# A ring of adjacency loads on Trainium2: from the ninth place on, two loads of 1 MB become one transfer of 2 MB

## The chip, the cores and the metric

The kernel runs on all eight cores of one Trainium2 chip. No core talks to another; each computes 512 rows of the output. The metric is the device time in microseconds of the slowest core. A core has TensorE (PE in the profile, its weight loads PEld), VectorE (DVE), ScalarE (ACT), GpSimd (POOL) and SyncE (SP), and 16 DMA engines that bring data from HBM to SBUF.

## What is computed

The reference, cut to what matters (N = 4096, C = 128, all float32):

```python
x_spec = jnp.einsum('nk,nc->kc', adj, x)                 # adj: 4096 x 4096, x: 4096 x 128
coefs = jnp.exp(-evals * jnp.clip(t[0], 1e-08, None))[:, None]
out = jnp.einsum('nk,kc->nc', adj, coefs * x_spec)
result = layernorm(x + out)                              # over the last axis
```

So adj is read once for the first product and, for each core's own 512 rows, used again in the second.

## The kernel before

Each core reads the whole of adj (64 MB) once, its rows rolled so that the core's own rows come first. adj is cut into nine blocks of columns (256, seven times 512, 256 wide) and into 64 loads of 1 MB, each 128 partitions by 2048 numbers, so 8 KB for a partition. In HBM the partitions of a load stand one behind another, with 512 bytes (`PAD`) between them. `ORDER` is the order in which loads are issued and used. A position in `ORDER` is called a place number here, `at`, from 0 to 63. From place 25 on, load and place number are the same.

**The ring.** SBUF holds eight loads, `raw[:, at % RAW]` with `RAW = 8`. SP issues every load (L369 in the profile, printed on the code as the `sp.dma_start(raw...)` call). From place 8 on it first waits until the load that stood there eight places ago has been used: until DVE has made `a_lo` of its last chunk (L358), and, if that load holds the core's own rows of a block, until PE has transposed them (`turned`, L361). These own loads stand at places 0, 1, 3, 5, 32 and 40, so the second wait is ahead of places 8, 9, 11, 13, 40 and 48. For blocks 6, 7 and 8 the transposed rows come from HBM instead (`adj_turned`, L353); the one of block 6 is issued right behind the load at place 48.

**A chunk.** A load has two chunks of 1024 columns (load 0 three, load 63 four smaller ones), 131 in all. ACT rounds a chunk to `a_hi` (L405); it is the only reader that waits for the landing. DVE computes `a_lo = raw - a_hi` (L491). PE multiplies it by the two parts of x: matmuls `x_hi`, `x_lo` by `a_hi` (L580, L581), which need `a_hi` alone, and after them `x_hi` by `a_lo` (L584). A chunk in a block 512 wide has four matmuls of the first kind and two of the second. There are seven buffers of each part (`SPLIT`). The programs of ACT and DVE are written so that they handle chunk c + 4 (`AHEAD`) where PE handles chunk c.

**Beside the chunks** a plan (`plan()`) gives each engine, at fixed chunks, the transposes of own rows (L613), their rounding into `at_hi` and `at_lo` (ACT L417, DVE L496), the copying, turning and scaling of the finished y of a block (L430, L623, DVE L514, ACT L437, DVE L521) and the second product (L630, L631, L634). After the last chunk come the rest of the second product and the layernorm.

**Landing.** Each place of the ring has a semaphore, `raw_loaded[at % RAW]`. `loaded(load, start)` gives ACT the semaphore and the count that say that its load has landed. Each transfer adds 16.

Of the kernel before, what the change touches and what calls it, by code (L numbers as in the profile page):

```python
# [25 lines left out]
P = 128  # L26
PAD = 128
N = 4096
C = 128
# [4 lines left out]
LOAD = 2048  # L34
# [5 lines left out]
LOADS = N * N // (P * LOAD)  # L40
RAW = 8
# [11 lines left out]
FIRST_KT = [s // P for s in STARTS] + [KT]  # L53
# [6 lines left out]
def own_load(b):  # L60
    return FIRST_LOAD[b] + OWN_AT[b]
# [8 lines left out]
GIVEN = [6, 7, LAST]  # L70
# [6 lines left out]

ORDER = [0, own_load(1), 1, own_load(2), 2, own_load(3), 3]
ORDER += [load for load in range(FIRST_LOAD[1], LOADS) if load not in ORDER]


PIECE_TABLE = []
# [5 lines left out]
X_PIECES = [(0, 4), (4, 8), (8, 16), (16, 24), (24, 32)]  # L88
X_AHEAD_OF = [(0, 0), (0, LOAD // 2), (1, 0), (2, 0), (3, 0)]
# [4 lines left out]
CHUNKS_OF = {}  # L94
# [7 lines left out]
def block_of_load(load):  # L102
    return max(b for b in range(BLOCKS) if FIRST_LOAD[b] <= load)
# [36 lines left out]
def plan():  # L140

    beside = {name: {} for name in ("turn", "park", "evict", "copy_y", "turn_y", "scale", "high", "low", "second")}

    def add(name, c, what):
        beside[name].setdefault(c, []).append(what)

    for b in range(BLOCKS):
        after, tiles = END[b], WIDTHS[b] // P
        own = CHUNKS_OF[own_load(b)][0]
        for j in range(tiles):  # L150
            kt = FIRST_KT[b] + j
            if b == 0:
                add("turn", CHUNKS_OF[0][-1], kt)
                add("evict", own + j, kt)
            elif b in EARLY:
                add("turn", own + 1 + j, kt)
                add("park" if b in PARKED else "evict", own + j, kt)
            elif b not in GIVEN:
                add("turn", own + 2 + j, kt)
            if b >= 1 and (b in PARKED or b not in EARLY):  # L160
                at_end = CHUNKS - AHEAD + (kt - FIRST_KT[AT_END[0]]) // 2
                add("evict", at_end if b in AT_END else END[b - 1] + 13 + j, kt)
        if b == LAST:
            continue

        copy, turn, scale, second = (-1, 3, 1, 7) if b == 0 else (2, 3, 5, 8) if b == LAST - 1 else (0, 5, 4, 11)
        add("copy_y", after + copy, b)
        add("turn_y", after + turn, b)
        add("scale", after + scale, b)
        add("high", after + scale + 1, b)  # L170
        add("low", after + scale + 1, b)
        for j in range(tiles):
            if b < LAST - 1 or j < 1:
                add("second", after + second + j, FIRST_KT[b] + j)
    return beside


def heat_layernorm(nc, x, adj, adj_turned, evals, t, out):
    beside = plan()

    with ExitStack() as ctx:
        def sb(name, shape, dt=F32):
            return ctx.enter_context(nc.sbuf_tensor(name, shape, dt))
# [4 lines left out]
        def sem(name):  # L188
            return ctx.enter_context(nc.semaphore(name))

        raw = sb("raw", [P, RAW, LOAD])
# [34 lines left out]
        raw_loaded = [sem(f"raw_loaded{k}") for k in range(RAW)]  # L226
        first_loaded = [sem(f"first_loaded{k}") for k in range(2)]
        last_loaded = [sem(f"last_loaded{k}") for k in range(4)]
        x_loaded = [sem(f"x_loaded{k}") for k in range(len(X_PIECES))]
# [15 lines left out]
        a_lo_ready = sem("a_lo_ready")  # L245
        chunk_done = sem("chunk_done")
        turned = sem("turned")
# [65 lines left out]
        def piece(flat, start, end):  # L313

            return flat[P * start:P * end].rearrange("(p c) -> p c", p=P)

        def padded_piece(load, start, size):

            place = P * start + P * PAD * (start // size)
            return adj[load, place:place + P * (size + PAD)].rearrange("(p c) -> p c", p=P)[:, :size]  # L320
# [4 lines left out]
        def loaded(load, start):  # L325

            if load == 0:
                return first_loaded[start * 2 // LOAD], 16
            if load == LOADS - 1:
                return last_loaded[start * 4 // LOAD], 16  # L330
            at = ORDER.index(load)

            return raw_loaded[at % RAW], 16 * sum(at % RAW == k % RAW for k in range(1, at + 1))

        def spectrum(parts, kt):
            b = block_of_kt(kt)
# [8 lines left out]
        @block.sync  # L345
        def _(sp):
            def load_turned(b):
                if b in ASIDE_BEFORE:

                    sp.wait_ge(at_lo_ready, FIRST_KT[ASIDE_BEFORE[b] + 1])  # L350
                width = OWN * WIDTHS[b] // P
                k = GIVEN.index(b)
                sp.dma_start(aside[:, ASIDE_OF[b], :width], adj_turned[k][:, :width]).then_inc(turned_loaded[k], 16)  # L353

            for at, number in enumerate(ORDER):
                if at >= RAW:
                    left = ORDER[at - RAW]
                    sp.wait_ge(a_lo_ready, CHUNKS_OF[left][-1] + 1)  # L358
                    b = block_of_load(left)
                    if left == own_load(b) and b not in GIVEN:  # L360
                        sp.wait_ge(turned, FIRST_KT[b + 1])  # L361
                for load, start, size in PIECE_TABLE:
                    if load != number:
                        continue
                    if (load, start) in X_AHEAD_OF:
                        k = X_AHEAD_OF.index((load, start))
                        first, end = X_PIECES[k]
                        sp.dma_start(x_raw(first, end), piece(x, first * C, end * C)).then_inc(x_loaded[k], 16)  # L368
                    sp.dma_start(raw[:, at % RAW, start:start + size], padded_piece(load, start, size)  # L369
                                 ).then_inc(loaded(load, start)[0], 16)  # L370
                b = block_of_load(number)
                if b in GIVEN and b not in AT_END and number == own_load(b):
                    load_turned(b)
            for b in AT_END:
                load_turned(b)

            sp.wait_ge(rows_ready_dve, OT // 2)
            sp.dma_start(out[:, OT // 2:], out_sb[:, OT // 2:]).then_inc(out_stored, 16)
            sp.wait_ge(out_stored, 32)
# [9 lines left out]
        def _(act):  # L389
# [10 lines left out]
            def split_high(c):  # L400
                act.wait_ge(*loaded(*CHUNK_TABLE[c][:2]))
                if c >= SPLIT:

                    act.wait_ge(chunk_done, c - SPLIT + 1)
                act.activation(split_chunk(a_hi, c), raw_chunk(c), ACT.Copy).then_inc(a_hi_ready, 1)  # L405
# [259 lines left out]
def build_program():  # L665
    nc = bass.Bass("TRN2", target_bir_lowering=False, num_devices=CORES)

    def dram(name, shape, kind):
        return nc.dram_tensor(name, shape, F32, kind=kind).ap()

    heat_layernorm(nc, dram("x", [P * NT * C], "ExternalInput"), dram("adj", [LOADS, P * (LOAD + 4 * PAD)], "ExternalInput"),
                   dram("adj_turned", [len(GIVEN), P, LOAD], "ExternalInput"),
                   dram("evals", [P, KT], "ExternalInput"), dram("t", [P, 1], "ExternalInput"),
                   dram("out", [P, OT, C], "ExternalOutput"))
    return nc
# [33 lines left out]
```

## Time and profile before

| | |
|---|---|
| time, median of 3 runs | 238.86 us (238.45 to 239.36) |
| profiled execution, core 3, the slowest: span | 236.5 us |
| around the span (238.86 less 236.5) | 2.4 us |
| spans of the eight cores | 234.9 to 236.5 us |
| PE, DVE, ACT busy | 220.5, 189.9, 164.5 us |
| transfers `raw<-adj` of 1 MB | 62, median 20.2 us from issue to landing |

The profile lists no time of its own for the profiled execution beyond its span, which runs from the first to the last instruction of the core. The median of the runs is 2.4 us above it. Busy time of PE comes from modelled ends of matmuls, so that a PE that is busy all the time is one that is always fed, and not necessarily one at its peak. All times below are from the start of the span.

### The profile page before, as it was taken

To read this page: it belongs to the slowest core of one execution; us is meant where nothing else is said; L and a number is where in the kernel's file an instruction comes from. 1 tells how busy PE (TensorE), PEld (TensorE's weight loads), DVE (VectorE), ACT (ScalarE), POOL (GpSimd) and SP (SyncE) were. 2 spreads that over 40 slices of the span, in tenths; PEclk is the share of its full clock that TensorE was granted. 3 is DMA by queue.
4 is the path that set the end of the run, shared out by engine and by line. 5 is a ranking of instruction groups with operands and counts; after the bars stand their busy time and mean duration, and the time that the engine had idled before them with its cause. 6 is when DMAs were issued, how large, how long until landed. Compare 5 with 4: busy or idle time off the path is not lost.

```text
span 236.5 us, 3851 instructions; the slowest of 8 cores (234.9 to 236.5 us)
## 1 busy us (share of the span) xinstructions
PE 220.5 (93%) x1102; PEld 184.2 (78%) x1102; DVE 189.9 (80%) x209; ACT 164.5 (70%) x204; POOL 0.7 (0%) x6
## 2 busy tenths in 40 slices
PE   4587879999999999999999999999999999999991
PEld 3565778888888888888888888888888888889960
DVE  1357998899778888998997996996786899879834
ACT  3366789868676769677976894896546987768612
POOL 1000000000000000000000000000000000000000
PEclk9999999999999999999999999999999999999997
DMA  5999999999999999999999999997999999999101
GB/s 148 263 328 342 326 351 333 328 345 341 338 349 341 339 327 334 333 348 331 344 339 341 324 339 338 334 337 267 301 331 327 342 345 353 333 340 344 67 0 44
DMA packets 11539, 72.35 MB, mean 306 GB/s; under 512 B 1536, under 2 KB 1792, under 8 KB 3328
## 3 DMA queue, kind: packets, MB, share of 16 engines
q1 hardware_dynamic: 11088, 71.96, 90.5%
q8 instruction: 10, 0.16, 0.3%
q10 hardware_dynamic: 432, 0.15, 0.2%
q14 instruction: 9, 0.07, 0.1%
HBM read 71.84 MB, written 0.26 MB: 305 GB/s over the span
## 4 chain that ended last, share of the span: by engine, by line
PE 85%; DMA 6%; DVE 2%; issue 2%; SPq 2%; ACT 1%; DVEq 0%; ACTq 0%
PE y_ps L580 17%; PE y_ps L581 17%; PE y_ps L584 17%; DMA raw<-adj 6%; PE turn_ps L580 6%; PE turn_ps L584 6%; PE turn_ps L581 6%; PE turn_ps L613 3%; PE o_ps L630 3%; PE o_ps L634 3%; PE o_ps L631 3%; PE yt_ps L623 2%; SPq L368 1%; ACT a_hi L405 1%; DVE a_lo L491 1%
## 5 line engine op out<-in xcount | busy, mean ns | idle before, releaser
L491 DVE TENSOR_TENSOR a_lo<-raw,a_hi 128x1024 fp32r<-128x1024 f32 (+1 forms) x131 | 152.0, 1196 | 28.1 <-ACT a_hi L405 26.9
L405 ACT ACTIVATE a_hi<-raw 128x1024 fp32r<-128x1024 f32 (+1 forms) x131 | 130.2, 1032 | 40.3 <-DMA raw<-adj 36.6
L580 PE MATMUL y_ps<-a_hi,x_hi 128*128 128x512 f32 (+1 forms) x224 | 80.8, 369 | 6.0 <-ACT a_hi L405 6.0
L581 PE MATMUL y_ps<-a_hi,x_lo 128*128 128x512 f32 (+1 forms) x224 | 79.0, 361 | 0.0
L584 PE MATMUL y_ps<-a_lo,x_hi 128*128 128x512 f32 (+1 forms) x224 | 60.6, 361 | 0.2
L580 PEld LDWEIGHTS y_ps<-a_hi,x_hi 128*128 128x128 f32 x224 | 42.7, 191 | 13.7 <-issue 7.5
L581 PEld LDWEIGHTS y_ps<-a_hi,x_lo 128*128 128x128 f32 x224 | 42.8, 191 | 6.2
L584 PEld LDWEIGHTS y_ps<-a_lo,x_hi 128*128 128x128 f32 x224 | 39.2, 190 | 7.4 <-issue 1.0
L580 PE MATMUL turn_ps<-a_hi,x_hi 128*128 128x512 f32 x64 | 25.5, 398 | 0.0
L581 PE MATMUL turn_ps<-a_hi,x_lo 128*128 128x512 f32 x64 | 25.0, 390 | 0.0
L584 PE MATMUL turn_ps<-a_lo,x_hi 128*128 128x512 f32 x64 | 19.7, 390 | 0.0
L437 ACT ACTIVATE s_hi<-ys_sb 128x512 fp32r<-128x512 f32 (+1 forms) x9 | 5.2, 583 | 15.7 <-DVE ys_sb L514 15.7
L613 PE MATMUL turn_ps<-ident,raw 128*128 128x128 f32 x88 | 13.1, 273 | 2.2 <-DVE at_lo L496 2.2
L584 PEld LDWEIGHTS turn_ps<-a_lo,x_hi 128*128 128x128 f32 x64 | 12.0, 188 | 2.6
L613 PEld LDWEIGHTS turn_ps<-ident,raw 128*128 128x128 f32 x88 | 10.4, 140 | 4.6 <-issue 2.8
L581 PEld LDWEIGHTS turn_ps<-a_hi,x_lo 128*128 128x128 f32 x64 | 12.0, 188 | 2.3
L580 PEld LDWEIGHTS turn_ps<-a_hi,x_hi 128*128 128x128 f32 x64 | 12.0, 188 | 2.3
L630 PE MATMUL o_ps<-at_hi,s_hi 128*128 128x512 f32 x32 | 13.2, 412 | 0.0
L496 DVE TENSOR_TENSOR at_lo<-aside,at_hi 128x512 fp32r<-128x512 f32 x18 | 12.0, 684 | 0.9 <-ACT at_hi L417 0.9
L631 PE MATMUL o_ps<-at_lo,s_hi 128*128 128x512 f32 x32 | 12.5, 391 | 0.0
L634 PE MATMUL o_ps<-at_hi,s_lo 128*128 128x512 f32 x32 | 12.2, 390 | 0.0
L417 ACT ACTIVATE at_hi<-aside 128x512 fp32r<-128x512 f32 x18 | 10.7, 617 | 1.8 <-DMA aside<-adj_turned 1.8
(49 smaller groups left out, 97.4 us busy)
## 6 DMA issues: line engine op xcount, KB each, us to landing
raw<-adj SPq DMA_DIRECT2D x62, 1024.0 KB, 20.2
aside<-adj_turned SPq DMA_DIRECT2D x2, 1024.0 KB, 16.1
raw<-adj SPq DMA_DIRECT2D x2, 512.0 KB, 7.4
aside<-x SPq DMA_DIRECT2D x2, 512.0 KB, 14.8
raw<-adj SPq DMA_DIRECT2D x4, 256.0 KB, 20.0
aside<-x SPq DMA_DIRECT2D x2, 256.0 KB, 5.4
ys_sb<-x SPq DMA_DIRECT2D x1, 512.0 KB, 23.7
aside<-adj_turned SPq DMA_DIRECT2D x1, 512.0 KB, 21.7
```

The source lines that it names most:

```text
L405: act.activation(split_chunk(a_hi, c), raw_chunk(c), ACT.Copy).then_inc(a_hi_ready, 1)
L417: act.activation(at_hi[:, kt % TURNED], turned_tile(kt), ACT.Copy).then_inc(at_hi_ready, 1)
L437: act.activation(s_hi[:, b % 2, :WIDTHS[b]], s_sb[:, :WIDTHS[b]], ACT.Copy).then_inc(s_hi_ready, 1)
L491: dve.tensor_tensor(split_chunk(a_lo, c), raw_chunk(c), split_chunk(a_hi, c).bitcast(F32), ALU.subtract).then_inc(a_lo_ready, 1)
L496: dve.tensor_tensor(at_lo[:, kt % TURNED], turned_tile(kt), at_hi[:, kt % TURNED].bitcast(F32), ALU.subtract).then_inc(at_lo_ready, 1)
L580: pe.matmul(y, x_hi[:, n], hi[:, columns], start=c == BEGIN[b] and i == 0, stop=False)
L581: pe.matmul(y, x_lo[:, n], hi[:, columns], start=False, stop=False)
L584: last = pe.matmul(y, x_hi[:, n], lo[:, columns], start=False, stop=c == END[b] - 1 and i == len(tiles) - 1)
L613: last = pe.transpose(turn_bank(kt)[:, u * P:(u + 1) * P], raw[:, place(own_load(b)), start:start + P], ident[:])
L630: pe.matmul(o_ps[:], spectrum(s_hi, kt), at_hi[:, kt % TURNED], start=False, stop=False)
L631: pe.matmul(o_ps[:], spectrum(s_hi, kt), at_lo[:, kt % TURNED], start=False, stop=False)
L634: pe.matmul(o_ps[:], spectrum(s_lo, kt), at_hi[:, kt % TURNED], start=False, stop=kt == KT - 1).then_inc(second_done, 1)
```

## The change

From place 8 to place 61 the loads are taken in pairs, 27 of them: (8, 9), (10, 11), to (60, 61). A new input, `adj_pairs`, holds for each pair and partition the 8 KB of the first load and the 8 KB of the second side by side, and 512 bytes of padding. One transfer brings 2 MB, in runs of 16 KB, into two neighbouring places of the ring. SP waits for both places before it issues it. The transfer adds 16 to the semaphore of the first place, and all chunks of both loads wait for that. Places 0 to 7, 62 and 63 are loaded as before. The bytes moved, and the work of ACT, DVE and PE, are the same. The load of `adj_turned` for block 6, which stood between the loads at 48 and 49, now comes behind the transfer of both.

```diff
+PAIRS = {at: (ORDER[at], ORDER[at + 1]) for at in range(RAW, LOADS - 2, 2)}
+SECOND = {second: first for first, second in PAIRS.values()}
...
             if load == LOADS - 1:
                 return last_loaded[start * 4 // LOAD], 16
-            at = ORDER.index(load)
-
-            return raw_loaded[at % RAW], 16 * sum(at % RAW == k % RAW for k in range(1, at + 1))
+            at = ORDER.index(SECOND.get(load, load))
+
+            return raw_loaded[at % RAW], 16 * sum(at % RAW == k % RAW for k in range(1, at + 1) if ORDER[k] not in SECOND)
...
+            def wait_for_place(at):
+                left = ORDER[at - RAW]
+                sp.wait_ge(a_lo_ready, CHUNKS_OF[left][-1] + 1)
+                b = block_of_load(left)
+                if left == own_load(b) and b not in GIVEN:
+                    sp.wait_ge(turned, FIRST_KT[b + 1])
+
             for at, number in enumerate(ORDER):
-                if at >= RAW:
-                    left = ORDER[at - RAW]
-                    sp.wait_ge(a_lo_ready, CHUNKS_OF[left][-1] + 1)
-                    b = block_of_load(left)
-                    if left == own_load(b) and b not in GIVEN:
-                        sp.wait_ge(turned, FIRST_KT[b + 1])
-                for load, start, size in PIECE_TABLE:
...
-                    sp.dma_start(raw[:, at % RAW, start:start + size], padded_piece(load, start, size)
-                                 ).then_inc(loaded(load, start)[0], 16)
+                if number not in SECOND:
+                    if at >= RAW:
+                        wait_for_place(at)
+                    if at in PAIRS:
+                        wait_for_place(at + 1)
+                        both = adj_pairs[(at - RAW) // 2].rearrange("(p c) -> p c", p=P)[:, :2 * LOAD]
+                        sp.dma_start(raw[:, at % RAW:at % RAW + 2].rearrange("p k c -> p (k c)"), both
+                                     ).then_inc(loaded(number, 0)[0], 16)
+                    else:
+                        for load, start, size in PIECE_TABLE:
...
                 b = block_of_load(number)
                 if b in GIVEN and b not in AT_END and number == own_load(b):
                     load_turned(b)
...
+        pairs = np.zeros((len(PAIRS), P, 2 * LOAD + PAD), adj.dtype)
+        for at, (first, second) in PAIRS.items():
+            pairs[(at - RAW) // 2, :, :LOAD] = loads[first]
+            pairs[(at - RAW) // 2, :, LOAD:2 * LOAD] = loads[second]
```

## Rows read from the trace of the kernel before

**Rows 1.** Page: the span; GB/s of the core in 40 equal slices

```profile
span 236.5 us, 3851 instructions; the slowest of 8 cores (234.9 to 236.5 us)
...
GB/s 148 263 328 342 326 351 333 328 345 341 338 349 341 339 327 334 333 348 331 344 339 341 324 339 338 334 337 267 301 331 327 342 345 353 333 340 344 67 0 44
```

**Rows 2.** Busy time by engine in two stretches, core 3

```profile
core 3: us, PE busy (x) PEld busy (x) DVE busy (x) ACT busy (x) POOL busy (x), PEclk, DMA share, GB/s
40.00:100.00 60.00, 60.00 (x290) 50.27 (x289) 51.27 (x50) 44.12 (x52) 0.00 (x0) 1.00 1.00 337
160.00:165.00 5.00, 5.00 (x24) 4.13 (x23) 3.12 (x4) 3.08 (x5) 0.00 (x0) 1.00 0.75 254
```

**Rows 3.** Waits, whole span: who waited, for whom, total, times, longest

```profile
ACT a_hi L405 <- DMA raw<-adj: 36.6, 38, 2.4
...
SPq L358 <- DVE a_lo L491: 108.0, 40, 5.0
SPq L361 <- PE turn_ps L613: 50.2, 6, 12.1
```

**Rows 4.** Waits of PE alone, 30 to 226

```profile
PE turn_ps L613 <- DVE at_lo L496: 1.4, 1, 1.4
```

**Rows 5.** Transfers to place 8, and to places 26 and 27: issue, us to landing

```profile
L369 SPq DMA_DIRECT2D raw<-adj x1: 328/328/328, 15.5 to 15.5; - x1
...
DMA to landing us min/median/max: 26.3/26.3/26.3
...
L369 SPq DMA_DIRECT2D raw<-adj x2: 328/328/328, 76.8 to 79.8; - x2
...
DMA to landing us min/median/max: 21.6/21.7/21.8
```

**Rows 6.** Timeline, core 3, places 26 and 27: start, length, instruction

```profile
101.49 2.01 ACT L405 ACTIVATE a_hi<-raw 128x1024 fp32r<-128x1024 f32 x2 [0.47 <-PE turn_ps L584]
...
102.15 0.62 PE L584 MATMUL turn_ps<-a_lo,x_hi 128*128 128x512 f32 x2
```

**Rows 7.** Timeline, core 3, place 51

```profile
180.38 2.01 ACT L405 ACTIVATE a_hi<-raw 128x1024 fp32r<-128x1024 f32 x2 [1.31 <-DMA raw<-adj]
...
181.54 2.36 DVE L491 TENSOR_TENSOR a_lo<-raw,a_hi 128x1024 fp32r<-128x1024 f32 x2 [0.96 <-ACT a_hi L405]
181.55 0.62 PE L584 MATMUL y_ps<-a_lo,x_hi 128*128 128x512 f32 x2
```

**Rows 8.** SP's wait at place 48, and issues at 47, 48

```profile
SPq L361 <- PE turn_ps L613: 12.1, 1, 12.1
...
L369 SPq DMA_DIRECT2D raw<-adj x1: 328/328/328, 142.4 to 142.4; - x1
...
DMA to landing us min/median/max: 20.1/20.1/20.1
...
L369 SPq DMA_DIRECT2D raw<-adj x1: 328/328/328, 159.3 to 159.3; - x1
...
DMA to landing us min/median/max: 7.1/7.1/7.1
```

**Rows 9.** The moved load of adj_turned: its issue, its first reader

```profile
159.71 0.38 SPq L353 DMA_DIRECT2D aside<-adj_turned  x1
...
185.47 0.61 ACT L417 ACTIVATE at_hi<-aside 128x512 fp32r<-128x512 f32 x1
```

**Rows 10.** Timeline, core 5, place 27; the span of core 5

```profile
100.89 0.70 PE L584 MATMUL turn_ps<-a_lo,x_hi 128*128 128x512 f32 x2
100.94 2.01 ACT L405 ACTIVATE a_hi<-raw 128x1024 fp32r<-128x1024 f32 x2 [0.57 <-DMA raw<-adj]
...
core 5: 235.4 us, clock 0.998
```

**Rows 11.** Timeline, core 5, place 59

```profile
204.51 2.01 ACT L405 ACTIVATE a_hi<-raw 128x1024 fp32r<-128x1024 f32 x2 [1.43 <-DMA raw<-adj]
...
205.37 0.62 PE L584 MATMUL y_ps<-a_lo,x_hi 128*128 128x512 f32 x2
```

More of the change, by code:

```diff
@@ L175, in plan, with heat_layernorm @@
     return beside
-def heat_layernorm(nc, x, adj, adj_turned, evals, t, out):
+def heat_layernorm(nc, x, adj, adj_pairs, adj_turned, evals, t, out):
     beside = plan()
@@ L353, in load_turned @@
                 sp.dma_start(aside[:, ASIDE_OF[b], :width], adj_turned[k][:, :width]).then_inc(turned_loaded[k], 16)
-            for at, number in enumerate(ORDER):
-                if at >= RAW:
-                    left = ORDER[at - RAW]
-                    sp.wait_ge(a_lo_ready, CHUNKS_OF[left][-1] + 1)
-                    b = block_of_load(left)
-                    if left == own_load(b) and b not in GIVEN:
-                        sp.wait_ge(turned, FIRST_KT[b + 1])
-                for load, start, size in PIECE_TABLE:
[L363 to L368, printed above, removed]
-                    sp.dma_start(raw[:, at % RAW, start:start + size], padded_piece(load, start, size)
-                                 ).then_inc(loaded(load, start)[0], 16)
+            def wait_for_place(at):
[4 more added lines that the diff above has]
+                    sp.wait_ge(turned, FIRST_KT[b + 1])
@@ new lines, in _ @@
+            for at, number in enumerate(ORDER):
+                if number not in SECOND:
[8 more added lines that the diff above has]
+                        for load, start, size in PIECE_TABLE:
+                            if load != number:
+                                continue
+                            if (load, start) in X_AHEAD_OF:
+                                k = X_AHEAD_OF.index((load, start))
+                                first, end = X_PIECES[k]
+                                sp.dma_start(x_raw(first, end), piece(x, first * C, end * C)).then_inc(x_loaded[k], 16)
+                            sp.dma_start(raw[:, at % RAW, start:start + size], padded_piece(load, start, size)
+                                         ).then_inc(loaded(load, start)[0], 16)
@@ L671, in build_program @@
     heat_layernorm(nc, dram("x", [P * NT * C], "ExternalInput"), dram("adj", [LOADS, P * (LOAD + 4 * PAD)], "ExternalInput"),
+                   dram("adj_pairs", [len(PAIRS), P * (2 * LOAD + PAD)], "ExternalInput"),
                    dram("adj_turned", [len(GIVEN), P, LOAD], "ExternalInput"),
@@ L701 @@
             pieces[load, place:place + P * (size + PAD)].reshape(P, size + PAD)[:, :size] = loads[load][:, start:start + size]
+        pairs = np.zeros((len(PAIRS), P, 2 * LOAD + PAD), adj.dtype)
+        for at, (first, second) in PAIRS.items():
+            pairs[(at - RAW) // 2, :, :LOAD] = loads[first]
+            pairs[(at - RAW) // 2, :, LOAD:2 * LOAD] = loads[second]
+        pairs = pairs.reshape(len(PAIRS), -1)
         turned = np.zeros((len(GIVEN), P, LOAD), adj.dtype)
@@ L705 @@
             turned[i, :, :OWN * WIDTHS[b] // P] = own.transpose(2, 1, 0).reshape(P, -1)
-        given.append({"x": mine, "adj": pieces, "adj_turned": turned, "evals": evals_by_tile, "t": t_everywhere})
+        given.append({"x": mine, "adj": pieces, "adj_pairs": pairs, "adj_turned": turned, "evals": evals_by_tile, "t": t_everywhere})
     results = run_bass_kernel_spmd(build_program(), given, core_ids=list(range(CORES))).results
```

## Prediction, made before the changed kernel was run

> **What bounds the kernel now.** I read the page first: a span of 236.5 us, and a stream from HBM that holds 324 to 353 GB/s from 18 us until it meets its one weak stretch near 160 us, and goes on to the end of the loads [rows 1]. So the DMA engines look like the bound. The stretches say that PE looks like it as well: from 40 to 100 us PE is busy for all 60 us and the DMA share is 1.00 [rows 2]. The waits decide between the two. ACT waits 36.6 us in 38 waits for landings [rows 3], but PE, for which ACT works, waits 1.4 us in all between 30 and 226 us [rows 4]. The reader is to see in this that ACT's waits cost nothing: between landing and PE there is a store of finished chunks, and it is never empty. PE sets the end and the stream runs beside it at nearly the same pace, with a margin of a few microseconds. Whatever eats more than this margin turns into idle PE time, and that is never won back, as PE has no idle time left to give up.
>
> The pace of the stream: the load of place 8 is issued at 15.5 and lands 26.3 us later, at 41.8; that of place 27 is issued at 79.8 and lands 21.6 later, at 101.4 [rows 5]. That is 19 loads in 59.6 us, 3.13 us for each MB. A transfer spends some 20 us in the queue, so six or seven are queued at any time.
>
> **What is removed and added.** 27 issues of SP fall away, 0.33 us each [rows 5], 8.9 us together. SP waits 158 us for places [rows 3], so this is worth nothing. Bytes and engine work stay the same.
>
> **The first load of each pair lands later.** Its chunks wait for the landing of both, so for the time at which the second one lands today: 3.13 us later than now. DVE too then meets four chunks in a burst. What it costs is the difference between the new time at which `a_lo` of the first chunk is ready and the time at which PE wants it. From ACT's start to DVE's start is 1.16 us (180.38 to 181.54), and two DVE passes take 2.36, one 1.2 [rows 7], so `a_lo` is there 2.4 us after ACT starts on the pair. The second and third chunk follow 1.2 us apart, PE takes 1.36 us or more for each, so the first chunk decides.
>
> I worked this difference out for each of the 27 pairs, taking as landing of the pair that of its second load today. Core 3's largest in the stretch up to place 47 is at (26, 27). ACT starts on 27 at 101.49, so `a_lo` of 26's first chunk would be ready at 101.49 + 2.4 = 103.9. PE starts on it at 102.15 today [rows 6]. PE has to stand still for 103.9 - 102.15, about 1.7 us. Smaller waits ahead of it are part of these 1.7 us and not added, since a PE that is already late by 1.1 finds 1.1 more margin at the next pair.
>
> **SP's wait for two places.** The first place of a pair now waits for the second: the pair is issued about 3 us later than its first load was, with 4 or 5 MB queued in front of it, which take over 12 us to flow. This hides it. The early places with a wait for `turned` also have cover: the pair (8, 9) is issued when place 9 is today, far ahead of the time at which its predecessors have landed.
>
> **The one place without cover is 48.** SP waits there 12.1 us for PE's transposes of place 40 and issues at 159.3; the load before it, issued at 142.4, lands at 142.4 + 20.1 = 162.5 [rows 8]. The stream has only 3.2 us of work queued, and that isn't enough: in 160 to 165 us the DMA share falls to 0.75, 254 GB/s [rows 2], as engines that finish early have nothing. This wait ends when PE has come to a certain chunk. If PE is 1.7 us late, the issue is 1.7 us late, and as the queue is drained already, every landing behind it is 1.7 us late too. So the margin that PE's lateness had bought is taken away again, and the pairs from 50 on are to be paid for anew. The largest on core 3 is (50, 51): ACT starts on 51 at 180.38, so `a_lo` of 50 would be ready at 182.8, and PE wants it at 181.55 [rows 7]: 1.2 us. Lower bound of this step: nothing (the drain hides the shift, and 1.2 is less than the 1.7 that PE is late anyway). Upper bound: all of it. I take the upper, since the row shows the queue already drained.
>
> **The moved load** of `adj_turned` was issued at 159.71 and now stands behind 49, one MB or 3.13 us later. Its first reader starts at 185.47 [rows 9]; issued with at most 3 MB in front, it lands over 10 us before that. No cost. The pair (48, 49) gets its bytes ahead of it, which is why its own lateness is none.
>
> **Tail.** The first product ends at about 226, and 62 and 63 stay single. The tail is unchanged.
>
> **Sum.** Core 3: 1.7 + 1.2 = 2.9 us, span 236.5 + 2.9 = 239.4. Another core could overtake it, so I did the same for core 5, at the other end: 100.94 + 2.4 = 103.3 against PE's 100.89, 2.4 us [rows 10]; at (58, 59) 204.51 + 2.4 = 206.9 against 205.37, 1.5 us [rows 11]; its span of 235.4 becomes 239.3. Two cores give the same end. The profiled span is 2.4 us under the median of the runs, so the time is 238.86 + 2.9 = 241.8 us.
>
> **What the larger transfer does to the rate** no row shows. The nearest are the slices between 18 and 160 us, 324 to 353 GB/s round 338 [rows 1, 2]: a pace 4% lower to 4% higher. I take no change for the forecast and keep both ends for the rivals.
>
> ACT waits for the full count of 16 of a transfer. The Trainium skill states the rule behind it (DMA: Bandwidth & Descriptors, section "Why a DMA increments its semaphore by 16 and not by 1"): only the full 16 means that all data has landed, and an intermediate value doesn't say which bytes have. By that rule nothing of the first load can be used early, and the delay above can't be avoided in part.
>
> **Rival A: the stream gets faster, and nothing is lost.** If runs of 16 KB let the DMA engines move more, landings come earlier. To erase the 1.7 us at place 27 the stream must win 1.7 in the 59.6 us since place 8, 2.9%, so 348 GB/s. On core 5 it must win 2.4, 4.0%. Slices of up to 353 GB/s speak for it; that the DMA share is 1.00 at 338 with 8 KB runs says that the engines, and not gaps between transfers, hold the pace, and fewer transfers don't help with that. Result: no change, 238.9. It can't be faster by much, as PE has no idle time to lose [rows 4]. Half of this gain would give a time near 240.
>
> The Trainium skill (same page, section "Measured (HBM→SBUF, 128 partitions, SWDGE, issued from GpSimd)") has a rule that speaks for this rival: larger transfers come nearer to the peak, 341 GB/s at 1 MB and 425 at 16 MB. The trace has 338 GB/s at 1 MB, which agrees; an estimate between the two figures of that page for 2 MB would be over the 348 that this rival needs, if transfers queued one behind another gained as single ones do.
>
> **Rival B: the delay at place 48 is made up.** The drain starts from the landing of the last loads and the engines that are slow today catch up. Then only the larger of the two waits counts: 1.7 us on core 3, 2.4 on core 5, whose span becomes 237.8: 1.3 us above 236.5, with core 3 at 238.2. Time 240.6. The drained queue speaks against it.
>
> **Rival C: a slower stream.** With 16 KB runs, or with fewer transfers queued, the pace falls by up to 4%: 2.4 us more at place 27, and 1.6 us more over the 13 loads behind 48. 241.8 + 4.0 = 245.8. Nothing speaks for it but that the rate is unmeasured.
>
> **That the runs aren't of 16 KB**, as the engines cut them again, changes nothing in the sum: the wait for both landings stays.
>
> **How the numbers follow.** Forecast 0.49, A in full 0.19, half of A or B 0.20, C 0.07, and 0.05 for a time below 237.7, for which I have no mechanism worked out beyond luck at place 48. Half a per cent, 1.2 us, is about what a measurement of this kernel can tell. Faster 0.05. Within half a per cent (237.7 to 240.1): A in full and a third of the halves, 0.25. Slower 0.70. The range holds the forecast with both ends of its second step and A: 238.5 to 244.0.
>
> **What would show it.** On the page, 27 transfers of `raw<-adj` of 2 MB and 8 of 1 MB where there are 62 of 1 MB now; ACT's waits for landings in half as many and twice as long pieces; PE with idle time of 1.7 to 2.5 us between 65 and 105 us, released by ACT or DVE, where it has none now; SP's issue at place 48 at about 161, a weak stretch of the stream about 1.7 us longer; a second idle stretch of PE of 1 to 1.5 us behind 175; and the last matmul of the first product at about 228.8. If the GB/s of the slices stand at 348 or above, rival A is right; if PE idles at (26, 27) but not behind 175, rival B. The prediction is wrong if PE stays fed all through.

## The result, and the profile after

The changed kernel takes 242.75 us, median of 4 runs (242.28 to 243.93), beside 238.87 (238.45 to 239.36) for the kernel before: 1.018 times as long, 95% interval 1.0147 to 1.0212, 3.9 us more. Forecast: 241.8, 2.9 more. The profiled execution's span grew by 4.6 us, from 236.5 [rows 1] to 241.1.

Page of the kernel after: the span, the GB/s in 40 slices, the chain of work by engine, and the two kinds of transfer of adj (KB each, median us from issue to landing).

```profile
span 241.1 us, 3824 instructions; the slowest of 8 cores (237.7 to 241.1 us)
...
GB/s 116 302 334 332 346 346 327 345 337 337 348 342 329 340 352 332 351 326 333 356 323 330 227 307 307 326 351 283 318 317 338 345 337 332 357 303 318 7 0 44
...
PE 65%; DMA 20%; DVE 6%; issue 4%; ACT 3%; SPq 1%; DVEq 0%; ACTq 0%
...
raw<-adj_pairs SPq DMA_DIRECT2D x27, 2048.0 KB, 18.0
raw<-adj SPq DMA_DIRECT2D x8, 1024.0 KB, 18.4
```

Against [rows 1], the slices with a full queue look as they did, round 338 GB/s, and there are now two weak stretches: the one near 165 us (283) and a new one at about 135 us (227). The chain of work by engine read like this before:

```profile
PE 85%; DMA 6%; DVE 2%; issue 2%; SPq 2%; ACT 1%; DVEq 0%; ACTq 0%
```

Now 65% of it goes over PE and 20% over transfers. The kernel is still PE's, but it now stops at landings on the way.

Waits of the kernel after, core 0 (who waited, line and tile, for whom: us in total, times, longest); the second fence is PE alone, from 30 to 226 us, core 3.

```profile
ACT a_hi L420 <- DMA raw<-adj_pairs: 32.8, 19, 3.1
...
ACT a_hi L420 <- DMA raw<-adj: 10.3, 7, 3.9
```

```profile
PE turn_ps L628 <- DVE at_lo L511: 1.3, 1, 1.3
PE y_ps L595 <- ACT a_hi L420: 1.1, 1, 1.1
PE turn_ps L599 <- DVE a_lo L506: 0.7, 4, 0.2
PE y_ps L599 <- DVE a_lo L506: 0.2, 1, 0.2
```

ACT waits in 26 pieces, where the slowest core of before had 38 [rows 3], the longest of them 3.9 us and not 2.4 (on core 3, the core of [rows 3], it is 29 pieces and 5.1 us). PE, which had one wait of 1.4 us [rows 4], now has seven. They add up to 3.3 us, too little to see the loss in, so I compared PE's progress instead: the end of a chunk's last matmul, after less before. The table has the lateness in us, on each core; it is worked out from the two traces. Behind place 7, ahead of the first pair, the two executions differ by 0.9 us either way already, by core.

| core | behind 17 | first chunk of 18 | behind 19 | behind 49 | behind 51 | end of first product |
|---|---|---|---|---|---|---|
| 0 | 1.3 | 2.1 | 3.0 | 2.9 | 4.4 | 5.4 |
| 1 | 1.3 | 2.4 | 3.3 | 3.3 | 3.3 | 3.3 |
| 2 | 0.9 | 1.5 | 2.4 | 2.3 | 2.3 | 2.4 |
| 3 | 0.4 | 1.2 | 2.1 | 2.1 | 3.8 | 4.1 |
| 4 | 2.1 | 2.6 | 3.5 | 3.5 | 4.2 | 4.3 |
| 5 | 2.1 | 3.1 | 4.0 | 3.7 | 5.2 | 5.7 |
| 6 | 0.8 | 1.2 | 2.1 | 2.0 | 2.0 | 2.3 |
| 7 | 2.1 | 2.6 | 3.5 | 3.5 | 5.3 | 5.3 |

There are two steps with a level stretch of 30 places between them. The first is complete behind place 19, well ahead of the forecast (26, 27). The second is at (50, 51), on the forecast pair, on five cores of eight. Busy time by engine in four stretches, core 3 of the kernel after, shows the same pattern: PE has idle time in the first and the third alone.

```profile
core 3: us, PE busy (x) PEld busy (x) DVE busy (x) ACT busy (x) POOL busy (x), PEclk, DMA share, GB/s
40.00:100.00 60.00, 59.07 (x275) 47.03 (x274) 49.33 (x49) 41.32 (x48) 0.00 (x0) 1.00 1.00 339
...
140.00:175.00 35.00, 35.00 (x167) 29.00 (x166) 28.91 (x30) 23.78 (x28) 0.00 (x0) 1.00 0.97 315
175.00:190.00 15.00, 13.76 (x60) 10.80 (x59) 8.68 (x8) 7.51 (x9) 0.00 (x0) 1.00 1.01 330
190.00:226.00 36.00, 36.00 (x197) 31.04 (x196) 33.44 (x36) 28.62 (x37) 0.00 (x0) 1.00 0.89 304
```

In 40 to 100 us PE runs 275 matmuls where it ran 290 [rows 2] (both pages have 1102 in all), though its idle time there is only 0.9 us: a short stall between the matmuls of one chunk hardly shows in a modelled busy time. The count and the lateness show it. The GB/s are 339 against 337, so bigger runs changed the stream little.

**The pair (18, 19).** Timeline of the kernel after, core 0, from 75.9 us; the pair landed at 75.8 (start, length, engine, line, operation; in brackets the idle time ahead and its releaser).

```profile
75.92 2.01 ACT L420 ACTIVATE a_hi<-raw 128x1024 fp32r<-128x1024 f32 x2 [2.33 <-DMA raw<-adj_pairs]
...
77.08 1.23 DVE L506 TENSOR_TENSOR a_lo<-raw,a_hi 128x1024 fp32r<-128x1024 f32 x1 [1.79 <-ACT a_hi L420]
78.22 0.68 DVE L529 TENSOR_TENSOR ys_sb<-yt_ps,coef 128x512 f32<-128x512 f32 x1
78.45 0.70 PE L599 MATMUL turn_ps<-a_lo,x_hi 128*128 128x512 f32 x2 [0.17 <-DVE a_lo L506]
...
78.83 1.22 DVE L506 TENSOR_TENSOR a_lo<-raw,a_hi 128x1024 fp32r<-128x1024 f32 x1
79.00 0.64 ACT L452 ACTIVATE s_hi<-ys_sb 128x512 fp32r<-128x512 f32 x1 [1.08 <-DVE ys_sb L529]
79.54 4.98 ACT L420 ACTIVATE a_hi<-raw 128x1024 fp32r<-128x1024 f32 x5
79.96 0.69 DVE L536 TENSOR_TENSOR s_lo<-ys_sb,s_hi 128x512 fp32r<-128x512 f32 x1
80.69 3.50 DVE L506 TENSOR_TENSOR a_lo<-raw,a_hi 128x1024 fp32r<-128x1024 f32 x3
...
82.06 0.69 PE L599 MATMUL turn_ps<-a_lo,x_hi 128*128 128x512 f32 x2 [0.16 <-DVE a_lo L506]
```

The first `a_lo` is ready about 2.4 us after ACT starts, as forecast (75.92 + 2.4 = 78.3). But the end of a block falls into this pair. Its scaling and splitting (L529 and L536 on DVE, 0.7 us each, and L452 on ACT, which waits 1.08 us for L529) stands between the chunks. The `a_lo` of the three chunks are ready at 78.31, 80.05 and 81.91: 1.74 and 1.86 us apart, where PE takes 1.36 for a chunk. So PE falls back by another 0.4 and 0.5 us. In the table this is the step from the second column of numbers to the third: 0.9 us on every core.

**Place 48.** The issues of SP at 48 and 50, core 3 of the kernel after (ns each, first and last start), and the landings from issue; then ACT's first pass over the second of the two pairs, from the timeline.

```profile
L374 SPq DMA_DIRECT2D raw<-adj_pairs x2: 327/328/328, 161.4 to 162.4; - x2
...
DMA to landing us min/median/max: 10.3/15.1/19.9
```

```profile
182.74 3.90 ACT L420 ACTIVATE a_hi<-raw 128x1024 fp32r<-128x1024 f32 x4 [5.11 <-DMA raw<-adj_pairs]
```

Issue at 161.4, against 159.3 [rows 8]: 2.1 us later, which is PE's lateness on this core. The pair (50, 51) lands at 162.4 + 19.9 = 182.3, where 51 landed alone at about 180.2: again 2.1 later. ACT starts on it at 182.74, against 180.38 [rows 7].

### The profile page after: what moved, and what is told of

Same layout as the page of the kernel before. It is cut to its first block, busy times and chain, and to the rows that moved or that the text cites. A ratio compares the mean times of both kernels' runs of the same rounds, so it can differ in the third digit from the quotient of the medians.

```text
span 241.1 us, 3824 instructions; the slowest of 8 cores (237.7 to 241.1 us)
## 1 busy us (share of the span) xinstructions
PE 223.8 (93%) x1102; PEld 182.8 (76%) x1102; DVE 188.7 (78%) x209; ACT 162.7 (67%) x204; POOL 0.7 (0%) x6
## 4 chain that ended last, share of the span: by engine, by line
PE 65%; DMA 20%; DVE 6%; issue 4%; ACT 3%; SPq 1%; DVEq 0%; ACTq 0%
PE y_ps L599 14%; PE y_ps L595 14%; PE y_ps L596 14%; DMA raw<-adj_pairs 14%; DMA raw<-adj 6%; PE turn_ps L599 4%; PE turn_ps L595 3%; PE turn_ps L596 3%; DVE a_lo L506 3%; PE o_ps L645 3%; PE o_ps L649 3%; PE o_ps L646 3%; PE turn_ps L628 2%; ACT a_hi L420 2%; PE yt_ps L638 1%
## 5 line engine op out<-in xcount | busy, mean ns | idle before, releaser
L599 PEld LDWEIGHTS y_ps<-a_lo,x_hi 128*128 128x128 f32 x224 | 38.7, 191 | 9.6 <-issue 4.0
L599 PE MATMUL turn_ps<-a_lo,x_hi 128*128 128x512 f32 x64 | 20.3, 398 | 0.6 <-DVE a_lo L506 0.5
L599 PEld LDWEIGHTS turn_ps<-a_lo,x_hi 128*128 128x128 f32 x64 | 11.5, 188 | 4.9 <-issue 2.8
L452 ACT ACTIVATE s_hi<-ys_sb 128x512 fp32r<-128x512 f32 (+1 forms) x9 | 5.2, 583 | 10.7 <-DVE ys_sb L529 10.7
```

The costliest lines, as they stand in the source:

```text
L452: act.activation(s_hi[:, b % 2, :WIDTHS[b]], s_sb[:, :WIDTHS[b]], ACT.Copy).then_inc(s_hi_ready, 1)
L599: last = pe.matmul(y, x_hi[:, n], lo[:, columns], start=False, stop=c == END[b] - 1 and i == len(tiles) - 1)
```

## The experiments

Each was timed beside the kernel before on the same chip, and they are spread over three chips. Chip 7 has runs 1 and 2 and the pairs at places 8 to 47 and 20 to 47; the kernel before takes 240.9 us there. Chip 2 has the pairs at 36 to 47 and at 48 to 61, run 4 and the halves to place 3; there it takes 241.1 us. Chip 3 has the one pair, the halves to place 6, and runs 6 and 7; there it takes 238.2 us. So only ratios are compared between them. 1.2 us is half a per cent.

On chips 7 and 2 the stream is slower. From the landing of place 9 to that of place 39, with single loads, it takes 3.19 us per MB in run 2 and 3.20 in the kernel with pairs at 48 to 61 (means over the cores), against 3.12 in the kernel before and 3.13 in run 6. So PE's margins are thinner on these two chips. The changed kernel itself was not timed beside any of the experiments.

**1. Only the wait.** The kernel before, with its 1 MB transfers and its own issues; ACT waits for both landings of a pair:

```
 act.wait_ge(*loaded(*CHUNK_TABLE[c][:2]))
+at = ORDER.index(CHUNK_TABLE[c][0])
+if RAW <= at < LOADS - 2 and at % 2 == 0:
+    act.wait_ge(*loaded(ORDER[at + 1], 0))
```

> The kernel before, with 1 MB transfers issued as before, but ACT waits for the landing of both loads of a pair (places 8 and 9, to 60 and 61) before it touches the first. It has the late landing of the change and nothing else of it. Theory (the landing is what costs): all of the change's 3.9 us, so 241.8 to 243.5, with PE's lateness built up by place 19 and again behind place 50. Rival 1 (SP's wait for two places, and the stream that it thins out, is what costs): 238.9 to 239.9. Rival 2 (half and half): near 241.

Measured: 245.47, ratio 1.0190 (1.0161 to 1.0219). Busy time by stretch, core 0:

```profile
core 0: us, PE busy (x) PEld busy (x) DVE busy (x) ACT busy (x) POOL busy (x), PEclk, DMA share, GB/s
40.00:70.00 30.00, 29.24 (x141) 23.22 (x142) 22.80 (x23) 19.09 (x22) 0.00 (x0) 1.00 1.00 336
70.00:84.00 14.00, 13.11 (x55) 8.97 (x54) 10.39 (x11) 9.72 (x11) 0.00 (x0) 1.00 0.99 323
100.00:175.00 75.00, 75.00 (x352) 61.93 (x351) 64.81 (x65) 53.10 (x63) 0.00 (x0) 1.00 0.99 318
175.00:190.00 15.00, 14.18 (x61) 10.39 (x60) 10.51 (x10) 8.45 (x9) 0.00 (x0) 1.00 1.01 331
```

That is as much as the change's 1.0180, with PE idle in the same places: up to 84 us, and behind 175. PE falls back on every core up to place 19, and by 1.8 to 2.1 us at (50, 51) on five cores of eight. Transfers of 2 MB, fewer issues and SP's order aren't needed for it. That the two ratios are so close counts for less, as this chip has the slower stream.

**2. Only SP's wait for two places.** Transfers of 1 MB, each with its own semaphore:

```
-if at >= RAW: (wait for the place at)
+if RAW <= at < LOADS - 2:
+    if at % 2 == 0:
+        wait_for_place(at)
+        wait_for_place(at + 1)
+elif at >= RAW:
+    wait_for_place(at)
```

> The kernel before, but SP waits for both places of a pair and then issues two transfers of 1 MB, each with its own semaphore. It has the late issue of the change and nothing of its late landing. Theory (the landing costs, and SP's wait has 12 us of queued transfers as cover): 238.5 to 239.5, no PE idle time between 30 and 226 us. Rival (late issue costs): 240.5 or more, with weak stretches of the stream at places 40 and 48.

Measured: 240.81, ratio 0.9989 (0.9961 to 1.0017), on the chip of run 1. The later issue costs nothing that can be measured, as priced.

**3. Pairs in one part of the ring only.** Five kernels, each the changed one with fewer pairs (the rest are single 1 MB loads as before):

```
-PAIRS = {at: ... for at in range(RAW, LOADS - 2, 2)}
+PAIRS = {at: ... for at in range(RAW, LOADS - 2, 2) if at < 48}          # or 20 <= at < 48, at >= 48, 36 <= at < 48, at == 26
```

First, places 8 to 47:

> The changed kernel, with pairs at places 8 to 47 only; 48 to 63 are single loads as before. Theory (first loss at (16,17) and (18,19), 2.1 to 4.0 us by core; the second at (50,51) and (56,57) is due to the late landing of the pairs there, on top of a stream that restarts late): only the first loss stays, 238.9 + 2.3 to 3.3, so 241.2 to 242.2, and PE loses nothing behind place 48. Rival (the late restart alone costs, whatever the transfers behind it): as much as the change, 242.7.

Measured: 243.41, ratio 1.0094 (1.0064 to 1.0125). Two stretches of core 0:

```profile
100.00:175.00 75.00, 75.00 (x353) 62.15 (x352) 65.09 (x66) 54.56 (x65) 0.00 (x0) 1.00 0.96 315
175.00:190.00 15.00, 15.00 (x70) 12.40 (x69) 10.68 (x11) 7.96 (x10) 0.00 (x0) 1.00 1.00 325
```

The first step is here, the second is gone: PE is busy for all 15 us. The issue at 48 is no earlier than in the changed kernel (162 to 164 us by core, 160 to 162 there), and that alone costs nothing.

Places 20 to 47, which leaves out the pairs in which the changed kernel lost its first step:

> The changed kernel, with pairs at places 20 to 47 only. In the change PE was already late when it came to (26,27), so the loss that I forecast there could not be seen. Theory (margins as read from the trace before): PE loses at (20,21) and (26,27), 1.3 to 2.5 us by core, 1.7 on core 3 and 2.4 on core 5, and nothing after; time 238.9 + 1.7 = 240.6, between 240.1 and 241.2. Rival (the margin at (26,27) was misread and only the block end near places 18 and 19 is narrow): 238.9 to 239.4.

Measured: 243.66, ratio 1.0105 (1.0072 to 1.0137), no less than with the pairs from 8 on; I had expected 1.7 us and got 2.5. The loss falls on the first pair there is, (20, 21), in one piece. Core 2:

```profile
core 2: us, PE busy (x) PEld busy (x) DVE busy (x) ACT busy (x) POOL busy (x), PEclk, DMA share, GB/s
78.00:84.00 6.00, 4.25 (x18) 2.95 (x17) 2.41 (x3) 1.85 (x2) 0.00 (x0) 1.00 1.00 330
84.00:88.00 4.00, 3.54 (x10) 2.60 (x11) 3.74 (x4) 3.00 (x4) 0.00 (x0) 0.72 0.98 340
```

PE is idle for 1.75 us of the first six, and the granted clock then falls to a mean of 0.72. The loss of 2 to 4.3 us by core has this in it on cores 0, 2 and 4. Core 7 was idle for 2.1 us of the same first six, and its clock stayed; its row behind them:

```profile
84.00:88.00 4.00, 3.33 (x14) 2.49 (x15) 3.55 (x4) 3.20 (x4) 0.00 (x0) 1.00 1.03 338
```

Places 36 to 47, which have the widest margins:

> The changed kernel, with pairs at places 36 to 47 only, where the trace before has margins of 2 us and more above what a pair needs. Theory (a pair costs what it takes over its margin): no change, ratio 0.997 to 1.003, PE without idle time from 100 to 226 us. Rival (each 2 MB transfer costs something by itself, in the stream or in clock): 6 of 27 pairs, so 1.004 or more.

Measured: 241.67, ratio 1.0022 (0.9999 to 1.0044). The time can't tell the cost of these six joint transfers from none. The trace can: against the trace of before PE falls back by 0.4 to 1.5 us, by core, at places 36 to 41, where the kernel with pairs at 48 to 61, on the same chip, loses nothing. PE does have idle time behind 100 us; core 0:

```profile
100.00:226.00 126.00, 125.43 (x610) 103.43 (x609) 106.25 (x107) 89.55 (x106) 0.00 (x0) 1.00 0.98 318
```

The margins weren't as wide as I had expected. By the prediction's working a pair at (38, 39) has 0.8 to 2.0 us to spare in the trace of before; in that of the kernel with pairs at 48 to 61, on this chip, it goes from 1.0 to spare to 0.8 too little.

Places 48 to 61:

> The changed kernel, with pairs at places 48 to 61 only. PE comes to place 48 as early as in the kernel before. Theory (margins of the pairs themselves: 1.2 us too small at (50,51) on core 3, 1.5 at (58,59) on core 5): 1.2 to 1.5 us, ratio 1.005 to 1.007. Rival (the stream's late restart is needed before a pair costs anything there): ratio below 1.003.

Measured: 244.28, ratio 1.0138 (1.0103 to 1.0172), 3.3 us for an expected 1.2 to 1.5. Core 4:

```profile
100.00:175.00 75.00, 75.00 (x353) 62.09 (x352) 62.48 (x63) 53.88 (x64) 0.00 (x0) 1.00 0.99 330
175.00:190.00 15.00, 12.09 (x51) 8.68 (x50) 10.54 (x10) 7.77 (x9) 0.00 (x0) 1.00 1.00 332
```

On a PE that no pair has made late the pairs behind 48 cost 3.3 us: 1.4 to 3.4 us by core at (50, 51), 2.2 in the mean, and some more up to (58, 59). Much of that belongs to the chip: by the prediction's working (50, 51) lacks 0.3 us in the mean of the cores in the trace of before, and 1.8 in that of run 5's first kernel, which has single loads there and ran on this chip. The two parts give 0.94% (chip 7) and 1.38% (chip 2), 2.3% in sum, and the whole wait on chip 7 (run 1) 1.9%. That fits a late PE bringing some margin to place 50, of which the late issue takes much back, but the chips differ, so it isn't shown.

One pair alone, the one that the prediction named, at (26, 27), on chip 3:

> The changed kernel with one pair, the one at places 26 and 27; all others are single loads. This is the term of my forecast by itself. Theory (margin read from the trace before: 1.3 to 2.5 us too small by core, 1.7 on core 3): PE loses 1.3 to 2.5 us there once and nothing elsewhere, ratio 1.005 to 1.010. Rival 1 (the pair is issued late and the stream catches up before it lands): 1.000 to 1.003. Rival 2 (an idle stretch in one piece costs more than its length, by the granted clock): over 1.010, with the clock below 1.00 behind it.

Measured: 240.49 against 238.17, ratio 1.0098 (1.0066 to 1.0129), 2.3 us. At the pair PE falls back by 4.3, 2.3, 3.0, 1.9, 1.6, 2.0, 2.5 and 0.6 us on cores 0 to 7, mean 2.3; the prediction's way of working it out, done on run 6 below, gives a mean of 1.8 (1.0 to 2.4). Nothing is lost behind it. Ahead of it core 3 falls back by 1.5 us at places 18 and 19, where no pair stands; core 4 of run 6, the kernel before itself, does so by 1.3 us. Core 0, the largest loss at (26, 27):

```profile
core 0: us, PE busy (x) PEld busy (x) DVE busy (x) ACT busy (x) POOL busy (x), PEclk, DMA share, GB/s
100.00:104.00 4.00, 2.02 (x8) 0.97 (x6) 1.81 (x3) 2.30 (x3) 0.00 (x0) 1.00 0.97 352
104.00:108.00 4.00, 3.83 (x11) 2.99 (x11) 4.00 (x5) 4.00 (x5) 0.00 (x0) 0.57 0.99 352
```

3.0 of its 4.3 us is lost up to the end of the pair's first chunk, in the stall; 1.3 behind it, at the lower clock. So one pair in the thin stretch costs about what all pairs up to 47 cost together: 0.98% here, and 0.94% and 1.05% for the pairs from 8 and from 20 on, on chip 7.

**4. The block's end two chunks later.** The changed kernel, with the scaling planned two chunks later, for blocks 1 to 6:

```
-... else (0, 5, 4, 11)
+... else (0, 5, 6, 11)
```

> The changed kernel, with the scaling and splitting of a block's spectrum (DVE L529 and L536, ACT L452) two chunks later in the programs of DVE and ACT; all else equal. In the changed kernel the pair (18,19) meets exactly this work at a block's end: between its first and its third chunk DVE has 2 times 0.69 us more to do and ACT waits for DVE. PE's lateness grows there from 2.07 to 2.95 us on core 0, after the first chunk. Theory (this work, and not the landing alone, makes the loss larger than forecast): 0.5 to 0.9 us faster than the change, ratio to the kernel before 1.012 to 1.016. Rival (the landing alone sets it): 1.018 as the change.

Measured: 246.12 against 241.09, ratio 1.0207 (1.0173 to 1.0240), no better. The step inside (18, 19) did shrink, from 1.3 to 2.0 us (behind 17 to behind 19, in the table above) to 0.1 to 1.1. The part behind the first chunk, 0.9 us on every core before, is under 0.05 on every core now: so it was the block's end. But 0.5 to 1.0 us came back at (26, 27) on seven cores, and more at 50 to 57. DVE on core 0 shows why:

```profile
104.98 0.68 DVE L529 TENSOR_TENSOR ys_sb<-yt_ps,coef 128x512 f32<-128x512 f32 x1
105.58 1.22 DVE L506 TENSOR_TENSOR a_lo<-raw,a_hi 128x1024 fp32r<-128x1024 f32 x1
106.72 0.69 DVE L536 TENSOR_TENSOR s_lo<-ys_sb,s_hi 128x512 fp32r<-128x512 f32 x1
```

The `a_lo` between the two is that of the second chunk of (26, 27). The edit put the end of block 1 behind the third chunk of (18, 19). It also put the end of block 2, which had stood behind the third chunk of (24, 25), behind the first one of the pair that asks for most. So the run shows what the block's end costs inside a late pair, but not what the change would cost with no block's end in one; that stays open.

**5. Can PE's margin be had otherwise?** The kernel before, with places 1 to 3 loaded in halves of 0.5 MB, each with its own semaphore, to give PE an earlier start:

```
+HALVES = [0, own_load(1), 1, own_load(2)]
-_size = LOAD // 2 if _load == 0 else
+_size = LOAD // 2 if _load in HALVES else
```

> The kernel before, with the opposite of the change: the loads at places 1, 2 and 3 come as two transfers of 0.5 MB, each with a semaphore of its own, so that ACT can start on the first half 1.5 us earlier. In the kernel before PE waits for landings only until 26 us. Theory: PE's stream of work starts up to 1.5 us earlier, but the narrow margins behind (0.1 us on core 5 and 0.8 on core 3 at place 26) give part of it back, 0.2 to 1.0 us faster, ratio 0.996 to 0.999. Rival (more and shorter runs slow the start): 1.000 or more.

Measured: 241.49, ratio 1.0003 (0.9981 to 1.0024). PE is 0.7 to 3.1 us earlier at chunk 5 than in the trace of before. Then it stands still, on core 3 for 2.9 us in one piece, and on six cores the clock falls. Core 3:

```profile
PE turn_ps L614 <- DVE at_lo L497: 4.6, 2, 2.9
```

```profile
27.00:30.00 3.00, 0.69 (x3) 0.21 (x2) 1.41 (x2) 2.56 (x4) 0.00 (x0) 1.00 0.98 314
30.00:34.00 4.00, 3.43 (x22) 3.46 (x23) 4.00 (x5) 3.93 (x6) 0.00 (x0) 0.75 1.03 342
```

So I carried the halves on to place 6, to take that stall away (`HALVES` with loads 2 and `own_load(3)`, 3 as well):

> The kernel before, with the loads at places 1 to 6 as two transfers of 0.5 MB each. With places 1 to 3 so, PE was 1.5 to 2 us earlier at its sixth and eighth chunk, then stood still for 2.9 us in one piece in front of the load at place 4, and the granted clock fell to 0.75 behind it; nothing was left of the gain. Now the first half of place 4 lands 1.5 us earlier too, so the idle piece is shorter. Theory (the clock ate the gain): PE's idle piece near 27 to 30 us under 1.7 us, clock 1.00 there, 0.2 to 1.0 us faster than the kernel before, ratio 0.996 to 0.999. Rival (what comes behind, evictions and narrow margins, gives it back anyway): 1.000.

Measured: 238.98 against 238.17, ratio 1.0028 (1.0009 to 1.0047). PE is about 1.5 us earlier at chunks 9 to 13, and nearly all of it is gone by place 20. The clock doesn't fall between 26 and 226 us on any core, and still nothing is won: so it wasn't the clock alone that ate the gain. PE's idle time shows where the thin margins take it back. Core 1:

```profile
30.00:70.00 40.00, 39.44 (x210) 33.31 (x209) 32.50 (x32) 29.51 (x36) 0.00 (x0) 1.00 1.00 339
70.00:84.00 14.00, 13.57 (x59) 9.88 (x58) 11.21 (x12) 9.48 (x11) 0.00 (x0) 1.00 1.01 332
```

A PE that comes earlier meets the stream earlier: it can't get ahead of a transfer.

**6. The kernel before once more**, as a base for the lateness of the last runs:

> The kernel before, unchanged, profiled on the chip on which the experiments run, where it takes some 241 us and not 238.9. Every theory: ratio 1.000 within 0.003. Its profile is to show what the chip with the slower runs does otherwise. Theory (its landings come 1 to 2 us later in the middle of the run, so the margins are narrower): PE has some idle time at places 18 to 30, which it had not on the first chip. Rival (the time is lost at the start or the end): PE is fed from 30 to 226 us as on the first chip.

Measured: 238.14 against 238.17, ratio 0.9999 (0.9978 to 1.0019). It ran on chip 3, where the kernel before is quick, so there is no trace of the kernel before on chip 7 or 2. The other traces show their slower stream (3.19 and 3.20 us per MB); what makes it slower stays open.

**7. The other way: smaller transfers.** The kernel before, every load but the last as two of 0.5 MB with runs of 4 KB, each with its own semaphore:

```
-_size = LOAD // 2 if _load == 0 else (one load)
+_size = LOAD // 4 if _load == LOADS - 1 else LOAD // 2
```

> The kernel before, with every load but the last as two transfers of 0.5 MB with runs of 4 KB, each with a semaphore of its own, into the same place: the opposite of the change over the whole run. The first chunk of each load can start 1.5 us earlier. Theory (what matters is how early the first chunk is there): never slower on a chip where the kernel before has idle time behind 30 us, ratio 0.993 to 1.000, provided the stream keeps its pace. Rival (runs of 4 KB make the stream slower, as a load then takes longer than 3.13 us): landings behind 100 us come later than in the kernel before, ratio above 1.002.

Measured: 242.45 against 238.17, ratio 1.0173 (1.0133 to 1.0214). Core 3, and under it the same core of run 6:

```profile
40.00:100.00 60.00, 59.68 (x276) 48.42 (x276) 50.78 (x49) 43.58 (x49) 0.00 (x0) 1.00 1.00 330
```

```profile
40.00:100.00 60.00, 60.00 (x280) 49.58 (x280) 50.84 (x51) 43.11 (x50) 0.00 (x0) 1.00 1.00 336
```

The finer grain would let each chunk start earlier, but from 40 to 100 us the stream gives 329 to 331 GB/s, by core, in place of 336 to 340, both at a full DMA share. From place 9 to 39 that is 3.25 us per MB in place of 3.13, and PE meets the later landings from about place 18 on. Of the sizes tried 1 MB is the best. No run beat the kernel before.

## Why the prediction came out as it did

**What bounds the kernel: held.** A thin margin between stream and PE sets the price of a delay: 0.98% for the one pair at (26, 27), 0.22% for six pairs at places 36 to 47. One figure was misread on the way: between 18 and 160 us the slices of [rows 1] end at 351 GB/s and not 353, which changes nothing in the sum.

**Issues, SP's wait for two places, moved load, tail: held.** Run 2 measured the second at 0.9989. The 27 fewer issues were priced at nothing, and run 1, which keeps them all, loses as much as the whole change. The moved load was not run by itself; the traces show no wait at it that wasn't there before.

**The joint landing is the loss: held.** Runs 1 and 2 settle it, on one chip: 1.0190 for the wait alone, 0.9989 for the late issue alone. The change itself gave 1.0180.

**The size and place of the first loss: missed.** The step that failed is "so the first chunk decides". I put the largest loss at (26, 27), 1.7 us on core 3 and 2.4 on core 5, with smaller ones ahead of it as parts of these. All of it came by (18, 19), 2.1 and 4.0. For the first chunk the working was good even there: done on the trace of before for (18, 19) it gives 1.1 us for core 3, and 1.2 was measured; with the landings as they came it is 0.2 us short on each of the eight cores. What it left out is the block's end between the chunks of that pair, 0.9 us more on every core. So that core 3's 2.1 lies near the forecast's 1.7 is luck, as it is made of other parts. On core 5 the landing was also 1.2 us later than the second load's before. When (26, 27) came, which asks for 1.3 to 2.6 us by the same working, PE was late by 2.1 to 4.0 already, and the pair landed up to 2.5 us earlier than 27 had alone: nothing was lost. I had compared the pairs by ACT's and DVE's passes over `raw` alone, and not by what else stands in their queues. Run 4 shows that the 0.9 us is the block's end; what the total would be without it is open, since run 4 moved another block's end into (26, 27).

**"The one place without cover is 48": half wrong.** Place 40 drains too. On core 0 its issue starts at 135.1, 1.6 us before the pair (38, 39) lands at 136.7, and the stream is weak there. Busy time by stretch, core 0 of the kernel after:

```profile
...
135.00:140.00 5.00, 5.00 (x24) 4.12 (x23) 5.00 (x6) 3.79 (x6) 0.00 (x0) 1.00 0.65 211
140.00:180.00 40.00, 40.00 (x190) 33.13 (x189) 31.85 (x32) 25.52 (x30) 0.00 (x0) 1.00 0.97 313
```

PE doesn't notice: it stays at 40 of 40 us behind it, and lateness doesn't grow, as the smallest margin between `a_lo` and PE at places 40 and 41 is still 2.1 us on this core. It is a gap in the stream that I missed and that costs nothing here.

**The late restart at 48 and the second loss: held for the issue, and for the landing on some cores.** The issue at 48 is later by PE's lateness on all eight cores, 2.0 to 3.8 us. "Every landing behind it" isn't late by the same: on core 3 that of 51 is, 2.1 us, but by core it is 0.6 to 4.9. The loss at (50, 51) was 1.7 us on core 3 for 1.2 forecast, and 1.5 on core 5, for which I had forecast 1.5 at (58, 59). On cores 1, 2 and 6 nothing is lost, and there 51 landed 1.1 to 1.4 us less late than PE was. With the landings as they came, the prediction's working gives no loss on these three and falls short by 0.5 us on each of the five others. About 0.3 of that is ACT: it starts 0.4 us behind the landing of this pair, and 0.14 behind that of (18, 19). Places 8 to 47 show that the late issue alone costs nothing, places 48 to 61 that the pairs behind 48 do: the second term belongs to the pairs. That the late issue keeps PE's lateness from paying for it is argued from the shifts above, and no run has it by itself.

**Sum.** 2.9 forecast, 3.9 measured. On the two cores that I summed the first term was short by 0.4 (core 3) and 1.6 (core 5) us, the second by 0.5 and nothing; small losses behind 51 add 0.3 and 0.5. The slowest core is now core 0 or 5, 5.4 and 5.7 us late at the end of the first product.

**Rivals.** A and C are out by the stream's pace: between the landings of places 9 and 39 it is 3.10 us per MB, mean over the cores, against 3.12. A needed 2.9% and got 0.8. By place 27 the landings are further ahead, by 0.9 us in the mean and on core 3 by 1.6 of the 1.7 that A needed, but at 19, where the loss fell, they come 0.7 us earlier to 1.2 later by core. The prediction's argument against A, the full DMA share at 338 GB/s, doesn't hold by itself: in run 7 the share is full at 330 too. In 40 to 100 us the cores have 329 to 331 GB/s at 0.5 MB, 336 to 340 at 1 MB and 337 to 341 at 2 MB, and on chips 7 and 2 331 to 336 at 1 MB and 329 to 336 at 2 MB. The Trainium skill (DMA: Bandwidth & Descriptors, section "Measured (HBM→SBUF, 128 partitions, SWDGE, issued from GpSimd)") has larger transfers come nearer to the peak. These figures agree with it in direction from 0.5 to 1 MB, and hardly from 1 to 2 MB. The page calls its figures those of a single core with the other core of the pair idle, while here all eight cores load; so the prediction's estimate from them was for another case. B is out by the second step, on five cores. That the runs aren't of 16 KB is out as well: the trace of core 3 has 3466 packets of 16384 bytes, where that of the kernel before has 10; 27 transfers in 128 such runs make 3456.

## What to carry to other kernels

A joint transfer makes its first half land when its second does. Price that by the margin at the thinnest pair, and add whatever else stands in the consumers' queues between the chunks of that pair. Where the producer runs just ahead of the consumer, one such pair costs about as much as twenty; where the margins were widest, at places 36 to 47, six pairs cost 0.2%, with 0.4% at the upper end of the interval. Whether larger transfers are quicker has to be read from the time per MB: the DMA share was full at 0.5, 1 and 2 MB alike, while the GB/s rose by 2% from 0.5 to 1 MB and by less than 1% from 1 to 2 MB.

## What the runs showed of the hardware

- In 40 to 100 us, by core, on the two quicker timings (the change's own and chip 3): 0.5 MB with 4 KB runs 329 to 331 GB/s; 1 MB with 8 KB runs 336 to 340; 2 MB with 16 KB runs 337 to 341. The step down is between 4 and 8 KB, or between 0.5 and 1 MB; these runs don't separate the two.
- The granted clock fell after some short idle pieces of PE: to means of 0.57, 0.72 and 0.75 in the 4 us after PE had been idle for 2.0 of 4, 1.75 of 6 and 2.3 of 3 us. These are mixes of the two levels, 1.2 and 2.4 GHz. It didn't always: with the pairs at 20 to 47 core 7 was idle for 2.1 of the same 6 us, and with the one pair core 1 for 1.8 of 4 us, and both stayed at 1.00. In the changed kernel, with its loss spread over several small stalls, the rows shown stay at 1.00 too.
- The same load lands earlier or later in two executions of the same program (the kernel before and run 6): by 0.3 to 3.1 us in the mean of places 8 to 62, by core. That is as much as PE's margins and more. So a cost like this can be given for the mean of the cores, but not well for one core.
